# The last layer's tile work in four groups of tiles beside the slice loop

### Which function is being tuned?

```python
def _layernorm(x, axis=-1, eps=1e-05):
    m = jnp.mean(x, axis=axis, keepdims=True)
    v = jnp.var(x, axis=axis, keepdims=True)
    return (x - m) / jnp.sqrt(v + eps)
...
        denom = segment_sum(e_exp, dst, num_segments=n)
        alpha = e_exp / denom[dst]
        msg = alpha[:, :, None] * z[src]
        out = segment_sum(msg, dst, num_segments=n)
        return out.reshape(n, N_HEADS * OUT_DIM)
...
        fx_mid = (x @ W_fx + b_fx).reshape(B, N, H, D).transpose(0, 2, 1, 3)
        x_mid = (x @ W_x + b_x).reshape(B, N, H, D).transpose(0, 2, 1, 3)
        temp = jnp.clip(temperature, 0.1, 5.0)
        slice_weights = jax.nn.softmax((x_mid @ W_slice + b_slice) / temp, axis=-1)
        slice_norm = slice_weights.sum(axis=2)
        slice_token = jnp.einsum('bhnc,bhng->bhgc', fx_mid, slice_weights)
...
        out_x = jnp.einsum('bhgc,bhng->bhnc', out_slice, slice_weights)
        out_x = out_x.transpose(0, 2, 1, 3).reshape(B, N, INNER)
        return out_x @ W_out + b_out
...
    x = x + _L1_gnn_ref(_layernorm(x, axis=-1), src, dst, L1_gnn_W, L1_gnn_a_src, L1_gnn_a_dst)
    x = x + _L1_ffn_ref(_layernorm(x, axis=-1)[None], L1_ffn_W_fx, L1_ffn_b_fx, ...)[0]
```

### What was edited?

The tiles are cut into four groups, 0 to 11, 12 to 23, 24 to 35 and 36 to 48. Only the first is divided, added and measured ahead of the slice loop. The other tiles go within the loop: GpSimd divides up to four tiles ahead, in place in `H2`, and VectorE adds and measures two tiles in each of the slices 0 to 5 and one in each of the slices 6 to 30, at the end of its step. Behind the last tile of a group VectorE turns its statistics; GpSimd now takes the power of -1/2, in place of ScalarE's square root and VectorE's reciprocal, and VectorE multiplies out the offset `nmr`. The normalization of a tile goes from VectorE to ScalarE, as an activation with scale and bias. The small operations for the slice weights now stand ahead of the first eight tiles, and the products on TensorE run beside them. `SWT` gets its tiles in another order of slots (`sw_slot`), so that the slots that lie on `H2` are written last, and for these a wait on `x3_ready` is added. The loops of GpSimd, VectorE and ScalarE around these slices, and ScalarE's last loop, are written out instead of looped. Three semaphores of an earlier stage are merged into one.

```diff
+GROUP3 = (0, 12, 24, 36, T)
+SWT_LOW = 24
+def done3(t):
+    return min(T, GROUP3[1] + 2 * (t + 1) if t < 6 else GROUP3[2] + t - 5)
+def sw_slot(t):
+    return (t + T - SWT_LOW) % T
+def behind3(t):
+    return [g for g in range(1, len(GROUP3) - 1) if done3(t - 1) < GROUP3[g + 1] <= done3(t)] if t else []
...
-            def divide(t, s, warm):
-                if warm:
-                    pool.wait_ge(x3_ready, t - 1)
-                nc.gpsimd.tensor_tensor(HS[:, s, :].rearrange("p (a h o) -> p a h o", a=1, h=GH),
-                                        H2[:, ds(t, 1), 0:D].rearrange("p t (h o) -> p t h o", h=GH),
-                                        RD[:, ds(t, 1), :].rearrange("p t (h a) -> p t h a", a=1).broadcast_to((P, 1, GH, GO)),
-                                        ALU.mult).then_inc(h3_ready, 1)
-            over_pairs(pool, (T - 1) // 2, 1, divide)
+            def divide(t):
+                h = H2[:, t, 0:D].rearrange("p (h o) -> p h o", h=GH)
+                nc.gpsimd.tensor_tensor(h, h, RD[:, t, :].rearrange("p (h a) -> p h a", a=1).broadcast_to((P, GH, GO)), ALU.mult).then_inc(h3_ready, 1)
+            def scale3(g):
+                pool.wait_ge(veps_ready, 4 + g)
+                lo, hi = GROUP3[g], GROUP3[g + 1]
+                nc.gpsimd.tensor_tensor(RS[:, lo:hi], RS[:, lo:hi], mhalf[:, :].broadcast_to((P, hi - lo)), ALU.pow).then_inc(rs_ready, 1)
+            ahead = GROUP3[1] + 4
+            for t in range(ahead):
+                divide(t)
+            scale3(0)
             pool.wait_ge(sum_ready, GROUPS)
             nc.gpsimd.memset(SWsum, 0.0).then_inc(sw_summed, 1)
-            def slices(t, j, i):
-                if past(t, 2):
-                    sum_slices(t - 2, (j - 2) % 4, P)
-                pool.wait_ge(l_max, t + 1)
-                lv = SW[j % 4].rearrange("p (h g) -> p h g", h=SH)
-                nc.gpsimd.tensor_tensor(lv, lv, ax[:, j % 2, :].rearrange("p (h a) -> p h a", a=1).broadcast_to((P, SH, SG)), ALU.subtract).then_inc(l_less, 1)
             def sum_slices(t, s, np_):
                 pool.wait_ge(sw_ready, t + 1)
                 pool.wait_ge(sw_summed, t + 1)
                 nc.gpsimd.tensor_tensor(SWsum[0:np_, :], SWsum[0:np_, :], SW[s][0:np_, :], ALU.add).then_inc(sw_summed, 1)
-            over(pool, T, 8, slices, 1)
+            for t in range(T):
+                for m in range(ahead, min(T, done3(t) + 4)):
+                    divide(m)
+                ahead = min(T, done3(t) + 4)
+                for g in behind3(t - 1):
+                    scale3(g)
+                if t >= 2:
+                    sum_slices(t - 2, (t - 2) % 4, P)
+                pool.wait_ge(l_max, t + 1)
+                lv = SW[t % 4].rearrange("p (h g) -> p h g", h=SH)
+                nc.gpsimd.tensor_tensor(lv, lv, ax[:, t % 2, :].rearrange("p (h a) -> p h a", a=1).broadcast_to((P, SH, SG)), ALU.subtract).then_inc(l_less, 1)
             sum_slices(T - 2, (T - 2) % 4, P)
             sum_slices(T - 1, (T - 1) % 4, LAST)
...
-            def row_stats():
-                me, mo, m, v, rs = BS[:, :, 1], BS[:, :, 4], MV[:, :, 0], MV[:, :, 1], RS[:, :]
+            def row_stats(lo=0, hi=T):
+                b = BS[:, lo:hi, :]
+                me, mo, m, v, rs = b[:, :, 1], b[:, :, 4], MV[:, lo:hi, 0], MV[:, lo:hi, 1], RS[:, lo:hi]
...
-            def residual3(t, s, warm):
+            def residual3(t):
                 dve.wait_ge(h3_ready, t + 1)
-                nc.vector.tensor_tensor(XH[:, ds(t, 1), :], XH[:, ds(t, 1), :], HS[:, s:s + 1, :], ALU.add).then_inc(x3_ready, 1)
-                if past(t, 1):
-                    dve.wait_ge(x3_ready, t)
-                    stats(t - 1, s, warm)
-            over_pairs(dve, (T - 1) // 2, 1, residual3)
-            dve.wait_ge(x3_ready, T)
-            stats(T - 1, 0, True)
-            step.at += T
-            dve.wait_ge(dve_step, step.at)
+                nc.vector.tensor_tensor(XH[:, t, :], XH[:, t, :], H2[:, t, 0:D], ALU.add).then_inc(x3_ready, 1)
+            def stats3(lo, hi):
+                for t in range(lo, hi):
+                    dve.wait_ge(x3_ready, t + 1)
+                    nc.vector.bn_stats(BS[:, t, :], XH[:, t, :]).then_inc(dve_step, 1)
+                    step.at += 1
+            def tiles3(lo, hi):
+                for t in range(lo, hi):
+                    residual3(t)
+                    stats3(max(lo, t - 1), t)
+                stats3(hi - 1, hi)
+            def offsets3(g):
+                lo, hi = GROUP3[g], GROUP3[g + 1]
+                dve.wait_ge(rs_ready, T + g + 1)
+                nc.vector.scalar_tensor_tensor(nmr[:, lo:hi], MV[:, lo:hi, 0], -1.0, RS[:, lo:hi], ALU.mult, ALU.mult).then_inc(nmr_ready, 1)
             dve.wait_ge(par2_in, 16 * 16)
             step(nc.vector.tensor_scalar(it[:, :], it[:, :], 0.1, 5.0, ALU.max, ALU.min))
@@ -1215,6 +1251,7 @@
             for q in range(PAIRS):
                 step(nc.vector.tensor_scalar(bxB[:, q, :], ones[:, :], bxc[:, q:q + 1], None, ALU.mult))
             dve.sem_inc(slp_turn, 1)
+            tiles3(0, 8)
             dve.wait_ge(wsl_psum, 1)
             itb = it[:, :].rearrange("p (h a) -> p h a", a=1).broadcast_to((P, SH, SG))
             for k in range(KC):
@@ -1223,49 +1260,44 @@
             step(nc.vector.tensor_tensor(bv, PB[6][:, :].rearrange("p (h g) -> p h g", h=SH), bsB.rearrange("p (a g) -> p a g", a=1).broadcast_to((P, SH, SG)), ALU.add))
             step(nc.vector.tensor_tensor(bv, bv, itb, ALU.mult))
             dve.sem_inc(wsl_ready, 1)
-            row_stats()
-            dve.wait_ge(sqrt_ready, 4)
-            step(nc.vector.reciprocal(RS[:, :], RS[:, :]))
-            def norm3(t, j):
-                if past(t, 8):
-                    dve.wait_ge(sw_turned, t - 7)
-                nc.vector.tensor_scalar(T3[j].rearrange("p (a d) -> p a d", a=1), XH[:, ds(t, 1), :], MV[:, ds(t, 1), 0], RS[:, ds(t, 1)],
-                                        ALU.subtract, ALU.mult).then_inc(t3_ready, 1)
-            for t in range(4):
-                norm3(t, t)
-            def logits(t, j, i):
-                if past(t, 2):
-                    weights(t - 2, (j - 2) % 4)
-                if past(t, 4):
+            tiles3(8, GROUP3[1])
+            dve.wait_ge(dve_step, step.at)
+            row_stats(GROUP3[0], GROUP3[1])
+            offsets3(0)
+            def logits(t):
+                if t >= 2:
+                    weights(t - 2, (t - 2) % 4)
+                if t >= 4:
                     dve.wait_ge(sw_turned, t - 3)
                     dve.wait_ge(sw_summed, t - 2)
                 dve.wait_ge(l_ready, t + 1)
-                nc.vector.tensor_tensor(SW[j % 4], PB[2 + j % 2][:, :], BSL, ALU.add).then_inc(l_kept, 1)
-                if past(t, 2):
+                nc.vector.tensor_tensor(SW[t % 4], PB[2 + t % 2][:, :], BSL, ALU.add).then_inc(l_kept, 1)
+                if t >= 2:
                     dve.wait_ge(l_less, t - 1)
                 dve.wait_ge(l_kept, t + 1)
-                nc.vector.tensor_reduce(ax[:, j % 2, :], SW[j % 4].rearrange("p (h g) -> p h g", h=SH), AX.X, ALU.max).then_inc(l_max, 1)
-                if before(t, T - 4):
-                    norm3(t + 4, (j + 4) % 8)
+                nc.vector.tensor_reduce(ax[:, t % 2, :], SW[t % 4].rearrange("p (h g) -> p h g", h=SH), AX.X, ALU.max).then_inc(l_max, 1)
+                for g in behind3(t - 1):
+                    offsets3(g)
+                lo, hi = done3(t - 1) if t else GROUP3[1], done3(t)
+                if hi > lo:
+                    tiles3(lo, hi)
+                for g in behind3(t):
+                    dve.wait_ge(dve_step, step.at)
+                    row_stats(GROUP3[g], GROUP3[g + 1])
             def weights(t, j):
                 dve.wait_ge(l_exp, t + 1)
-                b = step.at + 2 * t
                 s = 2 + j % 2
                 lv = SW[j].rearrange("p (h g) -> p h g", h=SH)
-                nc.vector.tensor_reduce(ax[:, s, :], lv, AX.X, ALU.add).then_inc(dve_step, 1)
-                dve.wait_ge(dve_step, b + 1)
-                nc.vector.reciprocal(ax[:, s, :], ax[:, s, :]).then_inc(dve_step, 1)
-                dve.wait_ge(dve_step, b + 2)
+                step(nc.vector.tensor_reduce(ax[:, s, :], lv, AX.X, ALU.add))
+                step(nc.vector.reciprocal(ax[:, s, :], ax[:, s, :]))
                 nc.vector.tensor_tensor(lv, lv, ax[:, s, :].rearrange("p (h a) -> p h a", a=1).broadcast_to((P, SH, SG)), ALU.mult).then_inc(sw_ready, 1)
-            over(dve, T, 8, logits, 1)
+            for t in range(T):
+                logits(t)
             for t in (T - 2, T - 1):
                 weights(t, t % 4)
-            step.at += 2 * T
...
-            act.wait_ge(veps_ready, 4)
-            nc.scalar.sqrt(RS[:, :], RS[:, :]).then_inc(sqrt_ready, 1)
+            def norm3(t):
+                if t in GROUP3:
+                    act.wait_ge(nmr_ready, GROUP3.index(t) + 1)
```

(68 more changed lines are left out.)

### What does the profiler show before the change?

One profiled execution on the slowest core, in us unless ns is written; L12 is line 12 of the kernel. 1 busy time (PEld: TensorE's weight loads), 2 busy tenths in 40 slices (PEclk: granted clock), 3 DMA queues, 4 the chain that ended last, 5 costly groups with the idle time before them and its releaser, 6 DMA issues.

```text
span 5129.4 us, 99767 instructions
## 1 busy us (share of the span) xinstructions
PE 3517.0 (69%) x16584; PEld 2463.6 (48%) x16585; DVE 3217.8 (63%) x10640; ACT 1570.7 (31%) x6173; POOL 3343.5 (65%) x3534
## 2 busy tenths in 40 slices
PE   2666666666666666779986666666666666665698
PEld 1444444444444444446664444544444444544357
DVE  5666666666666666773345666666666666666774
ACT  3110000000000000441234555555555555554232
POOL 3777777777777777003326777777777777776550
PEclk9887787888888877969997787777778777777898
DMA  5333333333333333000015555555555555554001
GB/s 163 104 104 105 105 104 104 104 104 103 104 104 104 105 104 103 15 17 1 0 34 156 161 160 159 163 160 158 160 162 157 158 164 159 162 160 130 0 0 50
DMA packets 218827, 560.54 MB, mean 109 GB/s; under 512 B 61555, under 2 KB 90485, under 8 KB 218430
## 3 DMA queue, kind: packets, MB, share of 16 engines
q0 software_dynamic: 151520, 417.33, 28.4%
q10 hardware_dynamic: 29952, 109.07, 6.1%
q1 hardware_dynamic: 36958, 30.73, 1.9%
HBM read 536.64 MB, written 20.26 MB: 109 GB/s over the span
## 4 chain that ended last, share of the span: by engine, by line
POOL 59%; issue 20%; PE 15%; DVE 3%; SPq 1%; DMA 1%; ACT 0%; DVEq 0%; POOLq 0%; ACTq 0%
POOL A L665 30%; POOL G L627 29%; PE PB L1741 3%; PE PB L1754 3%; PE PB L1941 2%; PE PB L1866 2%; PE PB L1873 2%; PE PB L1686 1%; PE PB L1778 1%; PE PB L1877 0%; POOL HST L689 0%; DVE XH L1200 0%; PE PB L1714 0%; DVE PB L872 0%; DVE BS L754 0%
## 5 line engine op out<-in xcount | busy, mean ns | idle before, releaser
L665 POOL DMA_INDIRECT A<-zTab,A x1564 | 1522.6, 974 | 542.9 <-issue 475.9
L627 POOL DMA_INDIRECT G<-hTab,A x1564 | 1493.2, 955 | 519.2 <-issue 476.1
L1644 PE MATMUL PB<-G,S 128*128 x3328 | 1211.3, 501 | 733.5 <-DVE A L829 303.9
L1644 PEld LDWEIGHTS PB<-G,S 128*128 128x128 f32 x3328 | 728.0, 242 | 919.0 <-issue 832.8
L1834 PE MATMUL PB<-G,w 128*128 128x260 f32 x1664 | 647.6, 527 | 476.6 <-DVE A L1153 204.4
L1546 ACT ACTIVATE G<-A,G 128x64 f32 x3328 | 816.9, 333 | 19.9 <-issue 11.2
L839 DVE TENSOR_TENSOR A<-A,PB 128x384 f32 x832 | 458.0, 550 | 572.8 <-PE PB L1646 571.2
L1834 PE MATMUL PB<-G,S 128*128 128x260 f32 x1664 | 597.1, 512 | 196.7 <-DVE G L1178 193.9
L827 DVE TENSOR_SCALAR S<-iota,DLS,WS 128x128 f32<-128x128 f32 x1664 | 594.1, 357 | 182.9 <-issue 85.1
L1834 PEld LDWEIGHTS PB<-G,w 128*128 128x128 f32 x1664 | 387.4, 254 | 613.9 <-DVE A L1153 286.4
L1357 ACT ACTIVATE DLS<-A 128x4 f32 (+1 forms) x416 | 85.4, 205 | 1792.2 <-PE PB L1646 1792.2
(11 more groups left out here) (332 smaller groups left out, 3693.4 us busy)
## 6 DMA issues: line engine op xcount, KB each, us to landing
rows<-dlTab ACTq DMA_DIRECT2D x104, 512.0 KB
HST<-dlTab ACTq DMA_DIRECT2D x104, 512.0 KB
G<-hTab,A POOLq DMA_INDIRECT x1564
A<-zTab,A POOLq DMA_INDIRECT x1564
zTab<-G SPq DMA_DIRECT2D x49, 130.0 KB, 1.9
hTab<-G SPq DMA_DIRECT2D x49, 128.0 KB, 1.7
XH<-in_x_dram SPq DMA_DIRECT2D x3, 2048.0 KB, 15.7
out_dram<-XH SPq DMA_DIRECT2D x48, 128.0 KB
```

Of the source, the lines that this page charges most:

```text
L627: pool.indirect_dma_start(GU[:, j * UB * SUB + c, :], None, hTab, bass.IndirectOffsetOnAxis(ap=SRCT[:, u * UB * SUB + c:u * UB * SUB + c + ...
L665: pool.indirect_dma_start(R2[:, j * UB * SUB + c, :], None, zTab, bass.IndirectOffsetOnAxis(ap=SRCT[:, u * UB * SUB + c:u * UB * SUB + c + ...
L1644: nc.tensor.matmul(PB[g][:, 0:D], S[:, g, b, :], G[:, ds(row + b * D, D)], start=(b == 0), stop=(b == SUB - 1))
```

### What were the times without the change?

| what | us |
|---|---|
| median of 3 executions | 5131.91 (5130.64 to 5141.9) |
| the profiled execution, its own time | 5131.21 |
| its span in the profile | 5129.4 |
| the last addition of the edge stage ends | 4728.9 |
| division, residual and statistics of 49 tiles | 4730.8 to 4780.1 |
| small operations, slice weights, row statistics | 4780.1 to 4792.05 |
| slice loop, first logits to last sums | 4793.8 to about 4998 |
| pace of its middle, by the chain of waits | 4.09 a slice |
| stage of the slice tokens | 4998 to 5037.9 |
| last loop over the tiles | 5037.9 to the end |

### What was expected?

TensorE was taken to bound the slice loop at 4.09 us a slice, with VectorE's serial tiles ahead of it. 37 us saved there less 9 us lost in the loop gave net 28 us: 5104 us, range 5094 to 5118.

### Did it help?

Change in run time: -0.55%.

| | us |
|---|---|
| before, median | 5133.29 (5130.64 to 5141.9) |
| changed, median | 5105.65 (5103.03 to 5106.75) |
| ratio | 0.9945, 95% interval 0.9929 to 0.9961 |
| span in the profile, before and changed | 5129.4 and 5103.8 |

A forecast was written before the change was run, and what follows sets the result against it.

The forecast's parts named there:

- The serial stretch: Ahead of the slice loop: first normalization begins near 4755 us instead of 4792, 37 us saved.
- wait for the parameters: Start of the stretch ahead of the loop: VectorE first waits for parameter traffic ending near 4735.7 us, 5.0 us.
- small operations for the slice weights: Ahead of the loop, after the parameters arrive: small operations taking 1.7 us.
- first eight tiles: Ahead of the loop: about 1.05 us a tile, 0.71 for the residual less overlap and 0.41 of statistics.
- power and offset: Last step ahead of the first normalization: 1.0 us.
- The loop: Slice loop: gives back 5.4 + 6.3 - 2.7 = 9 us.
- Slices with two tiles: First six slices of the loop: about 5.0 us each, 0.9 above 4.09, 5.4 us lost in all.
- row statistics and offsets of three groups: Within the loop on VectorE: three times 2.1 us, adding 6.3 us.
- a lead of 2.7 us: In the loop: VectorE's weights are ready about 2.7 us before TensorE needs them, a lead used up once.
- A slice with one tile: Next 25 slices of the loop: 4.0 to 4.1 us each, no loss worth a figure.
- The other side of the forecast: Shared slices: engines slow each other, 5.4 us per one-tile slice, about 48 us lost, 5143 us; chance of slower 0.03.
- The stages behind the loop: After the slice loop: these stages, like the last 18 slices, keep their times.

### Why the prediction held, and where its terms were off

**The main cause.** The kernel got 27.6 us faster (5133.3 to 5105.7 us) because the work on 37 of the last layer's 49 tiles (division, addition to `x`, statistics) left a stretch in which TensorE had next to nothing to do, and went beside a slice loop that TensorE bounds at 4.09 us a slice. With all the changed code but one single group of 49 tiles ahead of the loop, the kernel took 5129.56 us, ratio to before 0.9995 (0.9986 to 1.0005). So the grouping is worth 24 us by the medians. From the clamp of the denominators to the first normalization the traces have 63.14 us before, 60.24 with one group, and 26.20 with four: the grouping saves 34.0 us there. In the loop it costs 9.4 us, from 202.9 to 212.3. Of the 34.0 us 5.9 are the power of -1/2, which took 8.20 us over 49 columns and 2.31 over 12; most of the rest is the work of the 37 tiles.

The rest of the change, taken together, can't be told from nothing by the times (in the traces the stretch ahead of the loop is 2.9 us shorter and the loop 1.5). Ahead of the loop it gained by the division in place (alone, put into the kernel before, it made that kernel 11 us faster) and by TensorE's products for the slice weights, for which VectorE had waited 4.45 us. It lost by the power over 49 columns, 8.20 us where square root and reciprocal had taken 0.8, and by the wait of 5.55 us for the parameters, which now comes first.

**The serial stretch, forecast as 37 us shorter: 36.9.** The sum was right while its terms were not. That it came out so close is luck, since the misses cancelled. From the end of the reciprocal of the denominators to the first normalization it was to be 23.6 us and was 24.4:

| term | forecast | measured |
|---|---|---|
| wait for the parameters | 5.0 | 5.65 |
| small operations for the slice weights | 1.7 | 2.7 |
| first eight tiles | 8.4 | 5.9 |
| slice weights | 2.8 | 3.0 |
| four more tiles | 3.0 | 2.8 |
| row statistics | 1.7 | 1.7 |
| power and offset | 1.0 | 2.6 |

The eight tiles were priced as if GpSimd worked beside them; its 16 divisions ended 1.1 us after the first residual began, since VectorE had waited for the parameters in the meantime. The small operations were priced as in the kernel before, where they ran alone; their four products took 2.06 us beside divisions and 1.25 alone. The power was priced near the 0.55 us that one column takes in the same trace; 12 columns took 2.31 and 49 took 8.20 us, some 0.16 us for each further column.

**The loop, forecast as 9 us longer: 7.9.** Again the size was near and the split was off, so that part of the closeness is luck. Slices with two tiles were to take 5.0 us and took 5.12. The row statistics and offsets of three groups were to cost 6.3 us, less a lead of 2.7 us that VectorE has over TensorE and that was to be used up once. Only those of the second group cost anything: the fifth product of slice weights with rows on TensorE started 6.8 us behind the fourth in place of 5.1. Those of the last two groups cost next to nothing, although the statistics of the third group made VectorE take 6.03 us from one maximum to the next. A slice with one tile takes VectorE 3.74 us, not the forecast 4.0 to 4.1, and leaves 0.35 us in each to catch up; ahead of the third group's statistics VectorE's weights were ready 2.76 us before TensorE's product. So the lead was not used up once but won back and used again. By the sixth of these products TensorE was 7.7 us behind the pace of the kernel before (38.88 against 31.15 us after the first logits product), and the loop's whole loss is 7.9.

**What the two-tile slices really pay for.** The forecast took their 5.0 us for the work of two tiles. But a pair of residuals takes 1.60 us there, as the second starts beside GpSimd's subtraction and is done only after it. With ten divisions moved to just ahead of the loop and the same residuals where GpSimd rests, each took 0.42 us, the slice 4.27 us in place of 5.12, and the loop 207.7 us in place of 212.3. So, by one profile of each, 4.6 us of the loop's loss come from residuals that meet operations of GpSimd and not from the work of two tiles. The kernel took 5098.1 us, a gain over the changed kernel that isn't clear of the noise.

**The other side of the forecast, 5143 us through engines that slow each other in every slice,** did not come about here: in a slice with one tile the residual starts 0.16 us ahead of GpSimd's subtraction and takes 0.41 us. But the forecast had left out what decides it, the order in which the residual and the subtraction start, and a small step brings it about. With the normalization put back on VectorE ahead of the residual, 0.4 us of work, the residual started after the subtraction, took 1.27 us in each such slice, the pace was 4.90 us and the kernel 5136.2 us, no faster than before. With the same normalization behind the residual it took 5125.4 us (ratios to before 1.0008 and 0.9976). The loops took 242.7 and 226.7 us, against 212.3 with the normalization on ScalarE: 16.0 us are the order of starts, 14.4 the normalization on VectorE in the better place. The move of the normalization to ScalarE is thus what keeps the gain.

The Trainium skill's page "SBUF — State Buffer", section "Who interferes with whom", says that a VectorE instruction with two inputs in SBUF contends with a GpSimd instruction that reads SBUF, and in its words that "Issue order, not op shape, decides who blocks." This case's traces agree: 0.41 us for a residual that starts first, 1.27 us for one that starts 0.16 us late. A subtraction takes 1.15 us behind such a residual and 1.04 in the last slices, where neither residual nor normalization runs beside it; behind a normalization, in the kernel before, it took 1.13.

**The stages behind the loop** were forecast unchanged: 131.1 us before, 130.7 after.

### What carries over to other kernels?

When a stage walks over tiles on engines that have time to spare in the next, TensorE-bound stage, try to move all but the first few tiles there. Here that saved the serial time of the moved tiles, and lost what the engine's work came to above the bound in some of the steps, and what the engines held each other off. Before counting load, put the two-input operations of VectorE and GpSimd's operations of one step on one time line, and see which starts first; 0.4 us of other work in between turned a 0.41 us residual into 1.27 us. Compare stages and not spans where an earlier stage wanders by more than the effect, and check each term of a forecast and not only its sum.

### What did the runs show of the hardware that was not expected?

- VectorE's residual (two inputs of 256 columns in SBUF): 0.41 us if it starts ahead of GpSimd's subtraction, 1.27 us if 0.16 us behind its start.
- Where divisions follow each other on GpSimd without a pause, only the first residuals after a pause of VectorE's residuals are held off: they share a record of 1.38 us (1.36 us behind the slice weights), and then the engines alternate at 0.75 us a tile, against 0.66 without divisions.
- A normalization on VectorE, with one tensor input, cost 0.33 us from start to start when it started ahead of GpSimd's subtraction. When it started 0.64 us behind the subtraction's start it cost 0.59 us and ended 0.15 us behind the subtraction's end. The four small products of 128 columns for the slice weights took 1.25 us alone and 2.06 us beside divisions.
- GpSimd's power of -1/2: 0.55 us for 1 column, 2.31 for 12, 8.20 for 49.
- ScalarE's normalization with scale and bias took 0.60 us for the 256 columns that VectorE did in 0.40. No cost of it can be seen: TensorE was busy 90.0 of 90.0 us with it running beside.
